# First loads from two queues, and an unpadded first factor block

**Profile.** The page is one execution under the profiler, slowest core; times in us unless marked ns, Lnnn a source line. Parts: engine busy times, 40 slices in busy tenths (PEclk is TensorE's granted clock), DMA queues, the critical chain, the costliest instruction groups (busy, mean ns, idle before and its releaser), DMA issues.

```text
span 395.5 us, 4984 instructions
## 1 busy us (share of the span) xinstructions
PE 386.1 (98%) x1673; PEld 315.2 (80%) x1673; DVE 296.4 (75%) x191; ACT 211.2 (53%) x214; POOL 0.7 (0%) x5
## 2 busy tenths in 40 slices
PE   8699999999999999999999999999999999999995
PEld 3478888888888888888888888888888888888884
DVE  5658996777887776897767897677797777788732
ACT  3367556545566545465545565555455645455622
POOL 0000000000000000000000000000000000000000
PEclk9999999999999999999999999999999999999998
DMA  7991795577545567656567655567755657752222
GB/s 183 259 284 55 241 339 191 187 240 239 191 163 189 185 226 239 194 185 164 202 209 239 207 188 175 179 205 239 232 182 152 203 186 239 237 187 108 108 106 106
DMA packets 21801, 77.56 MB, mean 196 GB/s; under 512 B 4353, under 2 KB 4481, under 8 KB 17825
## 3 DMA queue, kind: packets, MB, share of 16 engines
q1 hardware_dynamic: 21792, 77.45, 59.8%
HBM read 35.75 MB, written 33.55 MB: 175 GB/s over the span
## 4 chain that ended last, share of the span: by engine, by line
PE 94%; DMA 3%; ACT 1%; SPq 1%; DVE 0%; issue 0%
PE y L391 29%; PE y L399 29%; PE y L395 29%; PE update L447 7%; DMA f_stack<-f_parts 1%; DMA f_parts<-factors 1%; ACT result L281 1%; SPq L163 1%; DVE f_parts L296 0%; DVE result L342 0%; ACT f_parts L223 0%; DVE f_first L326 0%; SPq L168 0%; SPq L174 0%; SPq L171 0%
## 5 line engine op out<-in xcount | busy, mean ns | idle before, releaser
L391 PE MATMUL y<-x_high,w_high 128*128 128x512 f32 x512 | 197.9, 392 | 0.1
L395 PE MATMUL y<-x_low,w_high 128*128 128x512 f32 x512 | 196.3, 389 | 0.0
L281 ACT ACTIVATE result<-y,bias 128x512 f32<-128x512 f32 x128 | 87.9, 690 | 163.7 <-PE y L399 158.7
L399 PE MATMUL y<-x_high,w_low 128*128 128x512 f32 x512 | 137.8, 389 | 0.0
L300 DVE SCALAR_TENSOR_TENSOR full_w<-update,base_w 128x2048 f32<-128x2048 f32 (+1 forms) x38 | 74.2, 1953 | 77.9 <-PE update L447 75.3
L391 PEld LDWEIGHTS y<-x_high,w_high 128*128 128x128 f32 x512 | 96.7, 189 | 21.5 <-issue 0.7
L399 PEld LDWEIGHTS y<-x_high,w_low 128*128 128x128 f32 x512 | 96.1, 188 | 20.0
L395 PEld LDWEIGHTS y<-x_low,w_high 128*128 128x128 f32 x512 | 96.1, 188 | 20.0
L342 DVE TENSOR_TENSOR result<-result,x_in 128x1024 f32<-128x1024 f32 (+1 forms) x65 | 78.0, 1200 | 10.4 <-ACT result L281 10.4
L296 DVE TENSOR_TENSOR x_low<-x_in,x_high 128x2048 fp32r<-128x2048 f32 (+1 forms) x38 | 73.9, 1946 | 4.1 <-ACT x_high L249 4.1
L296 DVE TENSOR_TENSOR w_low<-full_w,w_high 128x2048 fp32r<-128x2048 f32 (+1 forms) x38 | 74.0, 1947 | 0.6
(11 more groups left out here) (11 smaller groups left out, 5.6 us busy)
## 6 DMA issues: line engine op xcount, KB each, us to landing
out_t<-result SPq DMA_DIRECT2D x63, 512.0 KB, 3.5
x_in<-x_t SPq DMA_DIRECT2D x31, 1024.0 KB, 6.3
f_stack<-f_parts SPq DMA_DIRECT2D x93, 64.0 KB, 5.4
f_stack<-f_parts SPq DMA_DIRECT2D x62, 32.0 KB, 4.8
base_w<-w_t SPq DMA_DIRECT2D x4, 256.0 KB, 5.2
x_in<-x_t SPq DMA_DIRECT2D x4, 256.0 KB, 5.8
f_parts<-factors SPq DMA_DIRECT2D x1, 896.0 KB, 7.0
out_t<-result SPq DMA_DIRECT2D x2, 256.0 KB, 2.4
```

What stands on the lines that cost most here:

```text
L281: nc.scalar.activation(result[j % SLOTS][:, m, :], y[m][:, :], ACT.Gelu, bias=bias[:, bass.ds(b * CHUNKS + m, 1)]).then_inc(gelu_ready, 1)
L391: nc.tensor.matmul(y[m][:, :], w_high[slot][:, c, m * P:(m + 1) * P], x_high[slot][:, c, :], start=(c == 0), stop=False)
L395: nc.tensor.matmul(y[m][:, :], w_high[slot][:, c, m * P:(m + 1) * P], x_low[slot][:, c, :], start=False, stop=False)
L399: mm = nc.tensor.matmul(y[m][:, :], w_low[slot][:, c, m * P:(m + 1) * P], x_high[slot][:, c, :], start=False, stop=(c == CHUNKS - 1))
```

**Timings so far.**

- Median of 3 runs: 400.2 us
- Lowest and highest: 397.3 and 401.59 us
- Span of the profiled execution: 395.5 us
- TensorE matmul busy: 386.1 us (98%)
- VectorE busy: 296.4 us (75%)
- ScalarE busy: 211.2 us (53%)
- Moved by DMA: 77.56 MB, mean 196 GB/s

**Computes.**

```python
def _L0_cond_ref(x, u, v, b, W, fc_bias):
    inch = x.shape[-1]                                    # 512
    r = v.shape[-1]                                       # 16
    z1 = jnp.einsum('bfi,bir->bfr', x, v[:, 0]) / inch
    z = jnp.einsum('bfr,bor->bfo', z1, u[:, 0]) / r
    y = jnp.einsum('bfi,oi->bfo', x, W) + fc_bias + z + b
    return jax.nn.gelu(y, approximate=False)
x = x + _L0_cond_ref(x, f, f, cond[:, None, :], W, fc_bias)
```

**Patch.** SyncE now issues the 16-row factor block `f_first` first of all, then the four chunks of the base weights, then x of batch 1. ScalarE issues the four chunks of x of batch 0 and, after the first of these, the factors of group 0, all ahead of its first activation. `f_first` has 16 rows instead of 128, so its memset and semaphore are gone, and the first update contracts over 16 rows. The text of `first_update` is unchanged.

```diff
-        f_first = sb("f_first", [P, FEATURES], fp32)
+        f_first = sb("f_first", [RANK, FEATURES], fp32)
...
-        f_first_zeroed = sem("f_first_zeroed")
...
+            sp.dma_start(f_first[:, :], factors[0:RANK, 0, :]).then_inc(f_first_loaded, 16)
             for c in range(CHUNKS):
                 sp.dma_start(base_w[:, c, :], w_t[:, c, :]).then_inc(w_loaded[c], 16)
-                if c == 0:
-                    sp.wait_ge(f_first_zeroed, 1)
-                    sp.dma_start(f_first[0:RANK, :], factors[0:RANK, 0, :]).then_inc(f_first_loaded, 16)
-                if c == 1:
-                    sp.dma_start(f_parts[:, 0, 2, :], factors[:, 0, :]).then_inc(f_loaded[0], 16)
-                sp.dma_start(x_in[0][:, c, :],
-                             x_t[0].rearrange("(p c) f -> p c f", c=CHUNKS)[:, c, :]).then_inc(x_first_loaded[c], 16)
             load_x(0, 1)
...
+            for c in range(CHUNKS):
+                act.dma_start(x_in[0][:, c, :],
+                              x_t[0].rearrange("(p c) f -> p c f", c=CHUNKS)[:, c, :]).then_inc(x_first_loaded[c], 16)
+                if c == 0:
+                    act.dma_start(f_parts[:, 0, 2, :], factors[:, 0, :]).then_inc(f_loaded[0], 16)
             act.wait_ge(idle_zeroed, 1)
             nc.scalar.activation(idle_gelu[:, :], idle[:, 0:1], ACT.Gelu)
...
-            nc.vector.memset(f_first[:, :], 0.0).then_inc(f_first_zeroed, 1)
```

**Effect.** Faster: a run takes 0.8% less time than it did.

The kernel after takes 395.71 us (median of 10 runs, 395.27 to 396.69), the kernel before 400.63 us (median of 10 runs, 397.3 to 402.91). The ratio is 0.992 with a 95% interval of 0.989 to 0.995, within 1%. Ratios here leave out the slow runs, those of a kernel that lie over 1.5% above its fastest, so they need not equal the ratio of the medians: between the medians lie 4.9 us, 1.2%. The spread matters as much as the median. The runs before differ by 5.6 us, those after by 1.4 us.

A forecast was written before the change was run, and what follows sets the result against it. The prediction took TensorE to bound the kernel, held up by its wait for batch 1's stacked factors. A wait ending 1.7 us earlier plus 0.5 us of clock made 2.2 us off 400.2 us: 398.0 us, within 395.0 to 400.8 us.

The forecast's parts named there:

- The path: TensorE before batch 1's update: hardly a gap from 18.21 us on, so only moving that moment moves the end.
- the size of the wait that it began from: TensorE's wait for batch 1's stacked factors: 3.19 us; with the clock's share under 5 us in all.
- The clock's share: Clock of 0.86 from 12 to 20 us: a shorter wait may spare up to 1 us, counted as 0.5 us.
- The way it was thought to come: First-stage loads: 0.4 to 0.6 MB more moved, factors and copies about 1 us earlier, wait ending 1.7 us earlier.
- The rival: Batch 0: early 1 MB load holds back last x and weight chunks, TensorE waits, 401.5 us; no separate chance given.

**Why the prediction was right in its direction and too small.**

The prediction was 398.0 us within 395.0 to 400.8 us, most likely no change beyond 1%. The time, 395.71 us, lies in the range, and the ratio of 0.992 is within 1%, though its interval reaches 0.989. But the gain between the medians is 4.9 us where 2.2 us was summed up, more than twice as much, and two of the steps that led to the 2.2 us did not happen. That the time still lies in the range owes as much to the width of the range as to the account.

**The main cause of the measured gain.** Before, TensorE waited in batch 0 for the SBUF-to-SBUF copies that build the factors of batch 1. These copies stood behind the last chunks of x and a 1 MB load on the one queue, and they are there only when the slowest of the 16 DMA engines is through. That was at 18.0, 18.2, 20.5 and 22.0 us in four profiles with that order on one queue, and TensorE waited up to 6.9 us. With the chunks of x on ScalarE's queue it was at 16.7 to 17.7 us in three profiles, before TensorE asked for them, and none of the 29 runs of these three kernels took over 397.3 us. Two kernels show it. With the second queue alone, and the 128-row padding kept, the kernel took 396.2 us, ratio 0.990 to the kernel before. With one queue, padding kept, and only the 1 MB load moved behind the copies, it took 395.04 us, ratio 0.991.

**The path was named rightly.** The prediction said that the wait for the stacked factors is what moves the end. Seven of eight profiles bear this out: from the start of that update to the end of the span it is 375.6 to 377.5 us in them.

**The step that failed is the size of the wait that it began from.** It took the 3.19 us of one profile for the wait of the median run and said that all of the wait and the clock together are under 5 us. That profile was of the shortest run of ten. A second profile of the same kernel, of a run of 401.07 us, showed a wait of 6.89 us. In both profiles of that kernel the span ended some 377.3 us after the start of the update of batch 1 (18.21 of 395.5 us, 22.07 of 399.3 us). A median run of 400.63 us has a span near 398.8 us, so TensorE starts that update near 21.5 us in it. This is an estimate from the two profiles, not a traced run. After the change it starts at 18.77 us, which is 2.7 us sooner. The warning stood beside the profile: runs from 397.3 to 401.59 us and a span of 395.5 us.

**The clock's share was too small too.** It was put at 0.5 us, and at most 1 us, from the mean clock of 0.86 between 12 and 20 us. The low clock lasted longer than that stretch; the next row of the same view, of the kernel before, has 0.94:

```profile
20.00:30.00 10.00, 9.92 (x41) 7.75 (x40) 5.96 (x10) 6.34 (x11) 0.00 (x0) 0.94 0.90 278
```

With idle matmuls in the wait, and the copies landing within 0.2 us of where they did before, 376.0 us followed the start of the update where 377.3 us did, 1.3 us less; after the change 375.6 us follow it, 1.7 us less. So the terms are 2.7 + 1.7 = 4.4 us, and the profiled run of after was 0.5 us above its median, together 4.9 us. The sum must close, as the 21.5 us was worked out from the times; it shows how the gain divides and is no second proof. The Trainium skill says in "TensorE: Matmul & The Clock Gate", section "What's actually happening", that TensorE's clock has a half-rate and a full-rate state and that activity releases the lower one. The runs agree: the four matmuls of that update took 2.07 us after the waits of 3.19 and 6.89 us, and 0.91 us after the change.

**TensorE's own pace in batch 0 was left out.** The prediction let the wait swallow all that changes ahead of it, and summed up that the wait ends 1.7 us sooner. It had no term for the clock before the wait. Before the change TensorE was ready for the update of batch 1 at 15.02 us; after it, at 1.2 GHz until 15.07 us where the clock had risen at 7.60 us, it was ready only at 18.77 us. In the profile that the prediction was read from, the wait was over and the update started at 18.21 us, 0.56 us sooner than that. No wait is left, but TensorE itself now sets the start: with the clock up at 12.37 us in one of the kernels it started at 17.58 us.

**The way it was thought to come failed in part.** The wait was to end 1.7 us sooner as idle DMA engines would carry 0.4 to 0.6 MB more in the first stage and the copies would start 1 us sooner. By 12 us 2.73 MB had moved for 2.66 MB, less than 0.1 MB more. The factors landed at 7.16 us for 8.19 us, but the copies started at 9.68 us for 9.64 us. ScalarE splits the factors behind its work on the first piece of the weights, and the first chunk of the weights landed at 6.63 us for 3.90 us; ScalarE's own late table load added only some 0.15 us. Nor was it the earlier leave of the 1 MB load: held back to 6.60 us, with two queues, the kernel took 395.34 us. Nor an earlier issue of the copies: with the second queue and the padding kept they were issued from 12.6 us on, some 3 us later than before, and had landed at 17.62 us.

By the landings, what the second queue changed is the order on the DMA engines. The last chunk of x, ahead of the copies at 12.2 us before, landed at 15.6 us after, and the 1 MB load at 15.9 us for 16.4 to 20.0 us: the load and the copies no longer wait for those chunks. This reading is argued, as no kernel took the chunks of x out of the way on one queue. The Trainium skill says in "DMA: Bandwidth & Descriptors", section "Issuing engines are not separate DMA queues", that issuing from several engines only saves the sequencer's issue time. The runs differ: the second queue alone was worth 1.0% here, with the copies issued no sooner and, in the full change, hardly more bytes moved by 12 us. The Trainium skill says in "DMA: Bandwidth & Descriptors", section "Queues, rings and completion order", that a DMA engine takes turns between the queues it has work for, and these landings fit that.

**The rival did not happen.** Two queues sharing full DMA engines were to hold back the last chunks so that TensorE waits in batch 0. The chunks did come later, the last of x by 3.4 us, and the first chunk of weights landed at 6.63 us for 3.90 us. TensorE waited for neither. It was working at 1.2 GHz until 15.07 us; whether it would have waited at the full clock, no run shows.

**The 16-row block and its place.** With 16 rows alone the kernel took 399.35 us, ratio 0.997 (0.992 to 1.002), no gain that can be told. Second queue without it 396.2 us, with it 395.71 us, not run on the same chip at the same time, and so not told apart.

**What stays open.** Why one DMA engine falls behind with one queue is not known. In the profile of the kernel before with the wait of 6.89 us, the seven 8 KB packets of the load that began between 14 and 16 us took 656 ns each on average. In after the thirteen of that stretch took 311 ns. Small copies ran beside them in both, so the copies alone do not explain it. No kernel separated the two sorts of traffic and changed nothing else.

**What to carry to other kernels.**

A profile is one run: if the kernel's runs differ by more than the gain that is looked for, its span has to be placed among them before a wait is read off it. Transfers on which the next stage hangs belong ahead of large loads that are wanted later; moving one line did as much here as the second queue. A second queue also changes which load lands first: here the first chunk of weights came 2.7 us later, work that stood in program order ahead of the factors waited for it, and the 1 us won for the factors was gone.

**What the runs showed of the hardware.**

One of the 16 parts of a 1 MB load came 3.4 us after the other fifteen (16.6 and 20.0 us) in one profile of the kernel before. What stood behind the load on its queue had its last parts late too, one by one: two small loads at 20.3 and 20.5 us, and the copies at 20.8 to 22.0 us. With one queue and the 16-row block the same is seen, from 18.3 to 20.5 us.

TensorE's clock stayed low through the fp32 update on 16 rows. With one queue and 128 rows the clock record rose at 7.4 to 7.9 us in four profiles of three kernels, and with 16 rows and the same queue only at 14.3 us, though the update started at 4.1 us in both. The number of rows is not all of it: with two queues and 128 rows the update ran from 7.69 to 13.18 us, behind 4.1 us in which TensorE was idle, and the clock rose only at 13.74 us. After the change it rose at 15.07 us, and at 12.37 us with the load held back, each time after the full-height matmuls of batch 0 had begun at 9.05 us. TensorE's matmul busy time is longer for it, 388.6 us for 386.1 us. With one queue the 16 rows cost nothing that can be measured (399.35 us, ratio 0.997), and TensorE still had to wait 1.81 us there. With two queues the clock's rise 2.7 us sooner goes with a start of the update at 17.58 us for 18.77 us, and a span 1.2 us shorter.
